# The first batch's styles computed on VectorE from rows of the affine weights, all batches' styles on TensorE during the second chunk, and longer filler products ahead

**Trace summary.** One profiled execution on the slowest core, in us unless ns is written; L12 is line 12 of the kernel. 1 busy time (PEld: TensorE's weight loads), 2 busy tenths in 40 slices (PEclk: granted clock), 3 DMA queues, 4 the chain that ended last, 5 costly groups with the idle time before them and its releaser, 6 DMA issues.

```text
span 1495.2 us, 18846 instructions
## 1 busy us (share of the span) xinstructions
PE 1463.0 (98%) x6604; PEld 1200.3 (80%) x6604; DVE 965.9 (65%) x1661; ACT 730.5 (49%) x999; POOL 393.5 (26%) x362
## 2 busy tenths in 40 slices
PE   9994999999999999999999999999999999999997
PEld 7773778888888888888888888888888888888886
DVE  6667677678647774677557774777556764777443
ACT  7773454464445444454445443554445444544441
POOL 1000200406410471117320661137210842030003
PEclk9996899999999999999999999999999999999999
DMA  7874665655244532526262632544251724461014
GB/s 244 233 187 113 169 229 180 169 155 96 54 89 113 127 60 71 127 72 107 42 151 61 134 58 73 125 101 78 66 141 60 120 43 122 90 127 57 29 43 57
DMA packets 168221, 163.53 MB, mean 109 GB/s; under 512 B 111456, under 2 KB 111680, under 8 KB 167104
## 3 DMA queue, kind: packets, MB, share of 16 engines
q1 hardware_dynamic: 147120, 120.18, 32.0%
q0 software_dynamic: 20864, 42.14, 13.3%
q10 hardware_dynamic: 144, 0.01, 0.0%
HBM read 112.87 MB, written 33.75 MB: 98 GB/s over the span
## 4 chain that ended last, share of the span: by engine, by line
PE 96%; DVE 2%; POOL 1%; issue 1%; DMA 1%; POOLq 0%; ACT 0%; DVEq 0%; ACTq 0%
PE Pt L1817 20%; PE BBt L1817 19%; PE Pt L1757 18%; PE BBt L1757 18%; PE BBt L1746 6%; PE Pt L1701 5%; PE BBt L1526 5%; PE BBt L1542 1%; PE Pt L1563 1%; POOL out L608 1%; PE Pt L1715 0%; PE Pt L1591 0%; PE BBt L1730 0%; DMA cin<-in_condT 0%; DVE XF L1089 0%
## 5 line engine op out<-in xcount | busy, mean ns | idle before, releaser
L1817 PE MATMUL Pt<-RG 128*128 128x512 f32 x1176 | 283.5, 389 | 0.0
L1817 PE MATMUL BBt<-RG 128*128 128x512 f32 x1170 | 281.8, 390 | 0.0
L1757 PE MATMUL BBt<-XT,RG 128*128 128x512 f32 x1176 | 280.3, 389 | 0.0
L1757 PE MATMUL Pt<-XT,RG 128*128 128x512 f32 x1176 | 279.2, 389 | 0.0
L1757 PEld LDWEIGHTS Pt<-XT,RG 128*128 128x128 f32 x1176 | 220.6, 188 | 46.1 <-DVE PU L1332 0.3
L1757 PEld LDWEIGHTS BBt<-XT,RG 128*128 128x128 f32 x1176 | 220.5, 188 | 46.2
L1817 PEld LDWEIGHTS Pt<-RG 128*128 128x128 f32 x1176 | 220.4, 188 | 46.2
L1817 PEld LDWEIGHTS BBt<-RG 128*128 128x128 f32 x1170 | 219.1, 188 | 47.6 <-issue 2.3
L588 POOL DMA_INDIRECT slots<-VS,slot x192 | 206.0, 1073 | 58.5 <-issue 58.5
L1353 DVE TENSOR_TENSOR RG<-RAW,RG 128x512 fp32r<-128x512 f32 x98 | 68.0, 694 | 163.6 <-ACT RG L846 163.6
L846 ACT ACTIVATE RG<-RAW 128x512 fp32r<-128x512 f32 x98 | 61.8, 631 | 227.8 <-PE BBt L1817 227.8
(11 more groups left out here) (269 smaller groups left out, 1781.5 us busy)
## 6 DMA issues: line engine op xcount, KB each, us to landing
RAW<-in_W SPq DMA_DIRECT2D x224, 256.0 KB, 3.0
W1R<-in_W SPq DMA_DIRECT2D x32, 256.0 KB, 3.5
W2R<-in_W SPq DMA_DIRECT2D x32, 256.0 KB, 3.8
y_rows<-XR SPq DMA_DIRECT2D x32, 256.0 KB, 2.6
XB<-in_xT SPq DMA_DIRECT2D x7, 1024.0 KB, 7.0
slots<-VS,slot POOLq DMA_INDIRECT x192
B<-in_b SPq DMA_DIRECT2D x8, 256.0 KB, 7.4
WTraw<-in_WT SPq DMA_DIRECT2D x4, 256.0 KB, 5.1
```

The costliest lines, as they stand in the source:

```text
L1757: last = mm((Pt, BBt)[g % 2][:, bank, :], wslot(g)[:, a, w, 128 * k:128 * k + 128], XT[:, b, d, k, :], start=(begins and k == 0 and m == 0 ...
L1817: last = mm((Pt, BBt)[t // 4][:, t % 4, :], hslot(j)[:, a, hcol(t):hcol(t) + 128], wk(jj)[:, d, :], start=(j == 0 and m == 0), stop=(j == ...
```

**Old kernel.**

| what | before |
|---|---|
| time, median of 3 runs | 1497.66 us (1492.81 to 1499.59) |
| profiled execution, its own time | 1496.99 us |
| span of the profile | 1495.2 us |
| mean granted TensorE clock | 0.984 |
| PE busy | 1463.0 us (98%) |
| DVE busy | 965.9 us (65%) |
| ACT busy | 730.5 us (49%) |
| POOL busy | 393.5 us (26%) |

**Reference program.**

```python
def cond(x, w, weight, bias, affine_w, affine_b):      # x 8x512x512, w 8x256
    styles = w @ (affine_w / sqrt(256)).T + affine_b   # one factor per batch and input channel
    ws = weight[None] * styles[:, None, :]
    dcoefs = rsqrt(sum(ws * ws, axis=2) + 1e-8)        # one factor per batch and output channel
    y = einsum('blc,oc->blo', x * styles[:, None, :], weight) * dcoefs[:, None, :]
    return clip(y + bias, -256, 256)

# y: 4096 tokens of 512; eight experts, each takes the 1024 tokens of highest softmax score
scores = softmax(y @ Wr)
G, idx = top_k(scores.T, 1024)
h = gelu(y[idx] @ W1 + b1)                             # 512 -> 2048, per expert
out = x + scatter_add(idx, G * (h @ W2 + b2))          # 2048 -> 512
```

**Modification.** The styles of batch 0 are formed on VectorE: one instruction for each chunk multiplies rows of the affine weights (128 channels x 256, the bias as a 257th column) by the first batch's conditioning row, broadcast to all partitions, and sums along the row into `sty0`. The styles of all eight batches are still formed by small products on TensorE, now put between the products of the second chunk, with one VectorE instruction for all four chunks instead of four. The loads are in a new order, with the transposed affine weights `AWT` behind the second chunk of x, and x ahead of the weight in each chunk. ScalarE scales x ahead of casting the weight, and casts the weight in two halves. VectorE makes x's low part ahead of the weight's, and the low parts of batch 1 (`xm_lo(1, ...)`) come behind a block of constants. The filler is 10 products of 512 columns instead of 34 of 128, and the 6 further ones are gone. In `cond0` the high·low product comes ahead of the low·high one.

```diff
--- before.py
+++ after.py
@@ -3,7 +3,7 @@
 from contextlib import ExitStack
 
 
-def adaln_moe_kernel(nc, x0T, xT, x, condT, WT, biasT, affWT, WrT, W1, b1T, W2, b2, out):
+def adaln_moe_kernel(nc, x0T, xT, x, cond, condT, WT, biasT, affWT, affR, WrT, W1, b1T, W2, b2, out):
 
 
 
@@ -84,6 +84,11 @@
         WTraw = at("WTraw", 144, [128, 4, 512], f32)[:, :, :]
         AWT = at("AWT", 152, [128, 2, 512], f32)[:, :, :]
         XB = [at(f"XB{i}", 156 + 8 * i, [128, 4, 512], f32)[:, :, :] for i in range(2)]
+        AWR = at("AWR", 128, [128, 4, 257], f32)
+        CR = at("CR", 136, [128, 257], f32)
+        AWP = at("AWP", 138, [128, 257], f32)
         B2 = sb("B2", [128, 2, 512], f32)
         RH = sb("RH", [128, 5, NT, 8], bf16)
         HM = sb("HM", [128, NT, 8], bf16)
@@ -113,6 +118,7 @@
         BOS = sb("BOS", [128, 128], bf16)
         KCB = sb("KCB", [128, 3], bf16)
         KC0 = sb("KC0", [128, 7], bf16)
+        sty0 = sb("sty0", [128, 4], f32)
         cin = sb("cin", [128, 2 * NB + 4], f32)
         cT = cin[:, 0:2 * NB].rearrange("p (k b) -> p k b", k=2)
         affb = cin[:, 2 * NB:2 * NB + 4]
@@ -287,8 +293,10 @@
             else:
                 eng.wait_ge(s_v2l, 16 * n + 2 * (k - 8) + 2)
 
-        s_c = {n: sem(f"s_c_{n}") for n in ("aff", "cond", "small", "bias", "b1")}
+        s_c = {n: sem(f"s_c_{n}") for n in ("aff", "cond", "row", "small", "bias", "b1")}
+        s_ar = [sem(f"s_ar{i}") for i in range(3)]
         s_one = sem("s_one")
+        s_sty0 = sem("s_sty0")
         s_wt = [sem(f"s_wt{c}") for c in range(4)]
         s_x0 = [sem(f"s_x0{c}") for c in range(4)]
         s_x = [sem(f"s_x{i}") for i in range(2)]
@@ -402,10 +410,17 @@
 
         @block.sync
         def _(eng):
-            eng.dma_start(AWT, affWT).then_inc(s_c["aff"], 16)
+            eng.dma_start(CR[:, 0:256], cond[0:1, :].broadcast_to([128, 256])).then_inc(s_c["row"], 16)
+            eng.dma_start(AWR[:, 0, :], affR[0]).then_inc(s_ar[0], 16)
             for c in range(4):
+                if c == 1:
+                    eng.dma_start(AWR[:, 1, :], affR[1]).then_inc(s_ar[1], 16)
+                if c == 2:
+                    eng.dma_start(AWR[:, 2:4, :], affR[2:4].rearrange("c p n -> p c n")).then_inc(s_ar[2], 16)
+                    eng.dma_start(cin[:, :], condT).then_inc(s_c["cond"], 16)
+                    eng.dma_start(AWT, affWT).then_inc(s_c["aff"], 16)
+                eng.dma_start(XB[0][:, c, :], x0T[c]).then_inc(s_x0[c], 16)
                 eng.dma_start(WTraw[:, c, :], WT[c]).then_inc(s_wt[c], 16)
-                eng.dma_start(XB[0][:, c, :], x0T[c]).then_inc(s_x0[c], 16)
             eng.dma_start(XB[1], xT[1]).then_inc(s_x[1], 16)
             eng.dma_start(biasc[:, :], biasT).then_inc(s_c["bias"], 16)
             eng.dma_start(wr[:, :, :], WrT).then_inc(s_c["small"], 16)
@@ -681,15 +696,17 @@
                 eng.wait_ge(s_lg, b + 1)
                 eng.activation(ex[:, :, :], lg[:, :, :], ACT.Exp).then_inc(s_ex, 1)
 
-            eng.dma_start(cin[:, :], condT).then_inc(s_c["cond"], 16)
             for c in range(4):
-                eng.wait_ge(s_wt[c], 16)
-                eng.activation(wt(0, c), WTraw[:, c, :], ACT.Copy).then_inc(s_wth, 1)
-                eng.wait_ge(s_sty, c + 1)
+                eng.wait_ge(s_sty0, c + 1)
                 eng.wait_ge(s_x0[c], 16)
                 eng.activation(XC[:, 0, 0, c, :], XB[0][:, c, :], ACT.Copy,
-                               scale=sty[:, c, 0:1]).then_inc(s_xmh, 1)
+                               scale=sty0[:, c:c + 1]).then_inc(s_xmh, 1)
+                eng.wait_ge(s_wt[c], 16)
+                for h in range(2):
+                    eng.activation(wt(0, c)[:, 256 * h:256 * h + 256], WTraw[:, c, 256 * h:256 * h + 256],
+                                   ACT.Copy).then_inc(s_wth, 1)
                 eng.activation(WSQ[:, c, :], WTraw[:, c, :], ACT.Square).then_inc(s_wsq, 1)
+            eng.wait_ge(s_sty, 1)
             xm_hi(1, (0, 1, 2, 3))
             eng.wait_ge(s_c["small"], 16)
             eng.activation(RW[:, :, 0:E], wr[:, :, :], ACT.Copy).then_inc(s_wr, 1)
@@ -953,38 +970,46 @@
 
 
             eng.memset(ones[:, :], 1.0).then_inc(s_one, 1)
-            eng.wait_ge(s_c["cond"], 16)
-            def style(c):
-                eng.wait_ge(s_sp, c + 1)
-                eng.scalar_tensor_tensor(sty[:, c, :], (TB, IB, *AB)[c][:, 0:8], 1.0 / 16.0,
-                                         affb[:, c:c + 1].broadcast_to([128, NB]), ALU.mult, ALU.add).then_inc(s_sty, 1)
+            eng.memset(CR[:, 256:257], 16.0).then_inc(s_one, 1)
+            def style0(c):
+                if c == 0:
+                    eng.wait_ge(s_c["row"], 16)
+                if c < 3:
+                    eng.wait_ge(s_ar[c], 16)
+                if c == 0:
+                    eng.wait_ge(s_one, 2)
+                eng.scalar_tensor_tensor(AWP[:, :], AWR[:, c, :], 1.0 / 16.0, CR[:, :], ALU.mult, ALU.mult,
+                                         accum_out=sty0[:, c:c + 1]).then_inc(s_sty0, 1)
+                eng.wait_ge(s_sty0, c + 1)
 
             def xm_lo_chunk(b, c):
                 eng.wait_ge(s_xmh, 4 * b + c + 1)
-                eng.scalar_tensor_tensor(XC[:, b % 2, 1, c, :], XB[b % 2][:, c, :], sty[:, c, b:b + 1],
+                eng.scalar_tensor_tensor(XC[:, b % 2, 1, c, :], XB[b % 2][:, c, :],
+                                         sty[:, c, b:b + 1] if b else sty0[:, c:c + 1],
                                          asf(XC[:, b % 2, 0, c, :]), ALU.mult, ALU.subtract).then_inc(s_xml, 1)
 
-            style(0)
-            style(1)
+            style0(0)
             for c in range(4):
-                eng.wait_ge(s_wth, c + 1)
+                xm_lo_chunk(0, c)
+                eng.wait_ge(s_wth, 2 * c + 2)
                 eng.tensor_tensor(wt(1, c), WTraw[:, c, :], asf(wt(0, c)), ALU.subtract).then_inc(s_wtl, 1)
-                if c == 0:
-                    style(2)
-                xm_lo_chunk(0, c)
+                if c < 3:
+                    style0(c + 1)
                 if c == 1:
-                    style(3)
-                    eng.wait_ge(s_sty, 4)
+                    eng.wait_ge(s_sp, 4)
+                    eng.wait_ge(s_c["cond"], 16)
+                    eng.scalar_tensor_tensor(sty[:, :, :], Pt[:, :, 0:NB], 1.0 / 16.0,
+                                             affb[:, :, None].broadcast_to([128, 4, NB]), ALU.mult,
+                                             ALU.add).then_inc(s_sty, 1)
+                    eng.wait_ge(s_sty, 1)
                     eng.tensor_tensor(sty2[:, :, :], sty[:, :, :], sty[:, :, :], ALU.mult).then_inc(s_sty, 1)
 
             def xm_lo(b, cs):
                 eng.wait_ge(s_x[b % 2], 16 * ((b + 1) // 2))
                 for c in cs:
                     xm_lo_chunk(b, c)
-            xm_lo(1, (0, 1, 2, 3))
 
             eng.wait_ge(s_cst, 15)
             link(eng.tensor_scalar(Jm[:, :], Jt[:, :], 7, None, ALU.bitwise_and))
@@ -998,6 +1023,8 @@
             for m in range(10):
                 last = eng.tensor_scalar(TT[:, m, :], J8[:, :], 27 - 3 * m, None, ALU.logical_shift_left)
             link(last)
+            xm_lo(1, (0, 1, 2, 3))
             eng.wait_ge(s_wr, 1)
             eng.tensor_tensor(RW[:, :, E:2 * E], wr[:, :, :], asf(RW[:, :, 0:E]),
                               ALU.subtract).then_inc(s_wr, 1)
@@ -1497,9 +1524,9 @@
 
             def busy(n):
                 for k in range(n):
-                    mm(BB[0][:, 0:128], ones[:, :], ones[:, :], start=True, stop=True)
-            busy(34)
+                    mm(BB[0][:, :], ones[:, :], ones[:, None, :].broadcast_to([128, 4, 128]), start=True, stop=True)
+            busy(10)
 
             def style(c):
                 for k in range(2):
@@ -1511,7 +1538,7 @@
                 if o == 0:
                     eng.wait_ge(s_wsq, c + 1)
                     if c == 0:
-                        eng.wait_ge(s_sty, 5)
+                        eng.wait_ge(s_sty, 2)
                 mm((TB, IB, *AB)[o][:, 64:64 + NB], WSQ[:, c, 128 * o:128 * o + 128], sty2[:, c, :],
                    start=(c == 0), stop=(c == 3)).then_inc(s_dp, 1)
 
@@ -1530,24 +1557,32 @@
 
             def cond0(c):
 
-                order = [(o, a, d) for a, d in ((0, 0), (1, 0), (0, 1)) for o in range(4)]
+                order = [(o, a, d) for a, d in ((0, 0), (0, 1), (1, 0)) for o in range(4)]
                 if c == 3:
-                    order = [(o, a, d) for o in range(4) for a, d in ((0, 0), (1, 0), (0, 1))]
+                    order = [(o, a, d) for o in range(4) for a, d in ((0, 0), (0, 1), (1, 0))]
                 eng.wait_ge(s_xmh, c + 1)
                 for n, (o, a, d) in enumerate(order):
+                    if a == 0 and d == 0:
+                        eng.wait_ge(s_wth, 2 * c + o // 2 + 1)
                     if a == 1:
                         eng.wait_ge(s_wtl, c + 1)
                     if d == 1:
```

(34 more changed lines are left out.)

**After the run.** The kernel now needs 0.53% more time.

| what | before | after |
|---|---|---|
| time, median of 10 runs each | 1495.03 us (1492.81 to 1499.59) | 1503.74 us (1503.17 to 1504.88) |
| ratio after/before | | 1.0053, 95% interval 1.0043 to 1.0063 |
| profiled execution, its own time | 1496.99 us | 1504.48 us |
| span of the profile | 1495.2 us | 1502.6 us |
| mean granted TensorE clock | 0.984 | 0.986 |

What follows compares the result with a forecast made beforehand. The start of batch 1's first product, near 23.5 us, was taken as the bound, set by TensorE's slow first chunk and VectorE's dv. TensorE's 2.4 us gain ends as idle; dv comes 0.9 later: 1497.7 + 0.8, or 1498.4 us, range 1494 to 1502.

Steps and rivals of the forecast that it cites:

- The first product near 6.0 instead of 6.77: TensorE, first chunk: first style no longer waits for 512 KB of transposed affine weights, so products start 0.8 us earlier.
- The long products of ones hold the clock, worth 1.6 us: TensorE, first chunk: the filler should hold the clock, so twelve products take 3.01 instead of 4.61 us.
- Styles and demodulation cost the same wherever they stand: TensorE, head: moving styles and demodulation among the other products changes nothing in their cost.
- TensorE done with the demodulation sums near 18.3: TensorE, before batch 1: demodulation sums finish about 2.4 us earlier, near 18.3 us.
- In the second chunk VectorE also waits for the styles of TensorE: VectorE, second chunk: a wait for TensorE's styles on top of each chunk's 2.7 us loop; no size of its own.
- The last low part near 16.7 us: VectorE, end of the chunk loops: the last low part ends near 16.7 us instead of 14.
- the loop of 2.7 us for a chunk: Each chunk of the head runs as activation, cast, low part and next style, about 2.7 us.
- dv near 21.8, 0.9 later than before: VectorE, before batch 1: 2.0 us of constants and about 2.9 of four low parts delay dv to 21.8 us.
- the sum of the forecast: Whole kernel: 1497.7 + 0.8, or 1498.4 us, no change that counts.
- An idle stretch that might widen the low clock of the fourth and fifth slices: TensorE idle before batch 1, plus shifted phase: about 22 us lost now, a third more gives 1506 us; slower 0.05.
- The base: The time of 1497.7 us from which the forecast started, adding 0.8 us.

**Why the prediction was wrong.**

The forecast was 1498.4 us, no change that counts, with a range up to 1502; measured were 1503.74 us, a ratio of 1.0053 (1.0043 to 1.0063). The main cause: the change gave VectorE, in order behind the second chunk, an instruction that waits for style products which TensorE only runs behind 21 others, and 13 of these ran at the 1.2 GHz level. VectorE stood 6.1 us, so dv, the value that starts the demodulation factor, came at 27.50 instead of 20.88 us. TensorE then idled 2.4 us ahead of the second batch (batch 1), whose first 24 products took 7.34 instead of 5.50 us. With only that VectorE instruction moved behind the fourth chunk the kernel took 1499.8 us, a ratio of 1.0036, and batch 1's products into the third of its four banks started at 34.38 instead of 39.30 us (before the change 31.07).

That is about half of the 8.2 us lost up to there. The other 4.0 us TensorE lost by itself, with no wait for VectorE: its fourth chunk began at 24.67 instead of 20.69 us. Of this, 1.7 us are the later first product (8.43 instead of 6.77), about 1.0 a longer stretch at the low clock (5.4 instead of 3.4 us; an estimate, half of the difference), and about 1.0 the twelve further style products that now stand among the others (an estimate, three times the 0.34 us of four). With ScalarE's table load ahead of its waits, 14 instead of 10 long products of ones, the VectorE instruction behind the third chunk and the low parts of batch 1 behind the demodulation factor, all at once, the third bank started at 31.18 us and the ratio was 1.0009 (1.0000 to 1.0019).

Point by point:

- The first product near 6.0 instead of 6.77: it came at 8.43. I took it that 128 KB of rows land sooner than 512 KB of transposed weights. They landed at 5.33, where the 512 KB had been used at 4.89. The windows from 3 to 5 us show it. The columns are busy time (instructions) of PE, its weight loads, VectorE, ScalarE and GpSimd, then the granted clock, the DMA share and GB/s. Before:

```profile
3.00:4.00 1.00, 1.00 (x13) 1.00 (x12) 0.00 (x0) 0.00 (x0) 0.86 (x3) 1.00 1.02 378
4.00:5.00 1.00, 0.54 (x10) 0.39 (x7) 0.00 (x0) 0.00 (x0) 1.00 (x1) 1.00 1.08 410
```

  After, the first loads having rows of about 1 KB instead of 4 KB, the DMA engines are nearly as busy and move far less (170 against 378 GB/s from 3 to 4 us). That the row size is the reason was not tried by itself:

```profile
3.00:4.00 1.00, 1.00 (x3) 0.30 (x2) 0.00 (x0) 0.00 (x0) 0.86 (x3) 1.00 0.93 170
4.00:5.00 1.00, 1.00 (x4) 0.30 (x2) 0.00 (x0) 0.00 (x0) 1.00 (x1) 1.00 0.88 283
```

  Then x landed at 5.9, and only behind both waits came ScalarE's table load, 1.28 us, which before ran at 1.16 us in the shadow of the loads. The Trainium skill, "ScalarE: Activation LUTs", section "What ACT_TABLE_LOAD costs", states about 1283 ns for the load; the trace agrees with 1.28 us. With the load ahead of the waits the first product started at 7.20.
- The long products of ones hold the clock, worth 1.6 us: wrong in sign. The ten took 4.45 us, all at the low level, ended at 5.5, and the next product came 2.9 us later. The 21 products behind them took 7.56 us. With 17 long products of ones they took 5.03 us, and dv came 2.6 us sooner. The Trainium skill, "TensorE: Matmul & The Clock Gate", section "Wait — 56ns, not 53.3ns?", states 426.7 ns from start to start of 512-column products at 1.2 GHz and 215.7 ns at 2.4 GHz; the trace agrees with both: the products of ones start 427 ns apart in the changed kernel, and 216 ns apart at the end of the 17.
- Styles and demodulation cost the same wherever they stand: wrong for the styles. Before, 12 of the 16 style products ran while TensorE waited for the first chunk; four, 0.34 us, stood among the products. After, all 16 do, about 1.4 us at that price. With all four edits at once TensorE ran its first products at the high level, and still came to the fourth chunk at 20.95 us (before 20.84): the start, 0.3 later, and these styles take back most of what the clock gave.
- TensorE done with the demodulation sums near 18.3: they ended at 24.8, later than before and not 2.4 us earlier, for the three reasons named above: the late first product, the low clock and the style products among the others. The prediction took all of TensorE's terms as gains or as nothing, so it had no loss on that side.
- In the second chunk VectorE also waits for the styles of TensorE: named, but not sized. The last low part near 16.7 us leaves it about 1 us (an estimate, what is left beside a first low part near 6 us and the loop of 2.7 us for a chunk). It was 6.1 us, and the last low part ended at 22.7. This is the step that failed most. I had put TensorE's chunk at the high level and at an early start, so its delay and VectorE's were never chained.
- dv near 21.8, 0.9 later than before: it was 6.6 later (and the sum of the forecast added 0.8 for this 0.9). The 2.0 us of constants and 2.9 of low parts were sized right (2.1 and 2.74); they began at 22.65 instead of 16.7. With the waiting instruction moved behind the fourth chunk they fit ahead of dv, with 1.1 us to spare.
- An idle stretch that might widen the low clock of the fourth and fifth slices: an idle TensorE ahead of batch 1 was forecast, but for another reason (TensorE early, where it was late), so its 2.4 us fit by luck. A low clock followed it at once, in batch 1 (1.8 us). It did so in the two traces with a stretch of 2.4 us, this one and the one with 17 products of ones, and not in the others, whose stretch was 1.2 us or less; but the kernel with the table load ahead fell to 0.50 in the fourth chunk with no idle stretch before it. So that the stretch was the cause is likely and not shown. The later slices lost nothing: the shift falls from 8.2 to 7.5 us across them.
- The base: the forecast started from 1497.66 us, the median of three runs; ten gave 1495.03. So a change of 0.8 us was forecast and one of 8.7 measured, and the high base hid a part of the miss.

**What to carry to other kernels.**

When an instruction of engine A that waits for B is put into A's stream, write down where B will be by its slowest path, and what A has to do behind it that B or others need. Here TensorE's late and slow products held VectorE for 6.1 us, and VectorE then held TensorE for 2.4. Work moved off a wait onto the busy path is not free, even at the same length. A table load sits behind whatever waits are written ahead of the first activation, so a new wait there exposes it.

**What the runs showed of the hardware.**

- The granted-clock column shows 1.00 ahead of the first clock record of a trace; from 9 to 13 us of the changed kernel the pace (products of 512 columns 0.43 us from start to start, 0.23 later) is that of 1.2 GHz. Pace is the surer reading at the start.
- The same head can get a different clock in each execution. With ten long products of ones the next 21 products took 7.56, 6.35, 6.64 and 7.85 us in one trace each of four kernels whose TensorE stream there is the same (the last started 1.2 us sooner).
- From batch 1's third bank to the experts' first full group the same instructions took 137.2 us before, 136.5 after, 135.1 with the low parts moved, 136.4 with the style instruction moved and 138.2 with all four edits. This spread of 3 us, in a stretch where the clock falls and rises, is as large as the effects of single edits; so the place in the head says more than a median of a few runs.
